# Choosing the experts ahead of both weighted products instead of between them

## The chip, the cores and the metric

The kernel runs on one core of a Trainium2 chip. The metric is the device time of one execution in microseconds. The kernel before the change took 275.15 us in the median of three runs (274.77 to 275.65).

## The reference

The input x has 16 sequences of 512 tokens of 128 values, 8192 tokens in all. Each token is normalised (layer norm without weights). From the normalised tokens two branches are computed and added to x:

```
xn  = layernorm(x)
q, k, v = xn @ w_q + b_q, xn @ w_k + b_k, xn @ w_v + b_v         # 16 heads of 8 values
scores  = q . k[s-3 .. s+3] / sqrt(8)                            # 7 neighbours, -inf beyond the ends
attn    = softmax(scores) ; a = sum over the window of attn * v  ; branch 1 = a @ w_o + b_o
logits  = xn @ Wg.T + bg                                         # 8 experts
top 2 experts of each token, g = softmax of their two logits
h_e     = gelu(xn @ W1_e.T) (64 values) ; branch 2 = 2 * sum over the top 2 of g_e * (h_e @ W2_e.T)
out = x + branch 1 + branch 2
```

## The kernel before, in words

**Tiling.** Partition p holds the 64 consecutive tokens 64p to 64p+63, so that the window of a token lies on its own partition, but for a halo of three tokens at each end, which is computed apart. The 64 positions are done in 8 groups of 8 positions (1024 tokens), each group in two halves (h = 0, 1) of 4 positions. All eight experts are computed for every token; the choice of the top two becomes a gate value per token and expert, zero for the experts not chosen, by which the hidden values are multiplied.

**Streams and rounds.** Each engine has its own instruction stream, written out by hand in Python; the order in that stream is the order of execution, and only semaphores tie the streams together. There is no planner. After a hand-written start (group 0 and part of the next ones) every stream runs `body(t)` for t = 1 to 7. Round t finishes the attention of group t, while the gates and the experts of group t + 1 and the projections of group t + 2 are under way, as far as these groups exist (`active`).

**VectorE's round** (`body` at L953): `products(t, 0)` multiplies queries with the seven keys into the buffer `prod0` (L847); `low_part(t + 2)` computes the low halves of the transposed input (L795); `products(t, 1)` fills `prod1`; `scores(t)` sums half 1's products over a head's 8 values (L854); `softmax(t)` ends in probabilities in the PSUM banks `qbank0` and `qbank1` (L950), with eight statistics of group t + 4 in between, in rounds 1 to 3 only (L718). Then `weighted(t, h)` multiplies probabilities with the seven values into `prod0` and `prod1` again (L908), one instruction of 3584 values on each partition per half. Between the two halves stands `choose(t + 2)` (L805 to L828): for each of the 8 positions the sorted logits (MAX8, L812), then their places (a value load and an index search, L819), the difference of the best two (L821), and two comparisons that make the selection masks (L826). The places of a group from the third on are kept in the last 64 columns of `qbank0`. `choose` is called by `body` for t + 2 = 3 to 7.

**Who uses what the edit moves.** TensorE's `attention_out(t, h)` (L1150 to L1170) sums the seven weighted products and turns them in 28 transpositions (L1167); it waits for `weighted(t, h)` by the semaphore `s_pv`. TensorE's order around it is:

```
experts_out(t, 0), experts_out(t, 1), hidden(t+1, chunks 0 to 5), attention_out(t, 0),
hidden(t+1, chunks 6, 7), transposes(t+3), [next round] attention_out(t, 1), project_out(t, 0),
scores_T(t+1), project_out(t, 1), scores(t+1), gates_T(t+2), project(t+3)
```

ScalarE copies the result of `attention_out` (L601), and then in its order the last expert chunks (L572), the queries of half 1, the exponential of the gates (L607) and the high part of the transposed input (L528), which `low_part` needs. Its copy of the next queries into `qbank0` (`q_in`, L589) waits for `weighted(t, 0)` (`s_pv`) and for `choose(t + 2)` (`s_top`). VectorE's `products(t + 1, h)` waits until `attention_out(t, h)` is done (`s_oT`), as it overwrites the same buffer. GpSimd starts the gating of hidden values of round t + 1 (`gated`, L453) when `choose(t + 2)` is done; it also finishes the statistics that VectorE has taken (`scale_group`, L371) and makes the gate values (`weigh`, L427 and L442).

Of the kernel before, what the change touches and what calls it, by code (L numbers as in the profile page):

```python
# [77 lines left out]
def past(n, least):  # L78

    return not isinstance(n, int) or n >= least  # L80


def active(n):

    return not isinstance(n, int) or 0 <= n < GROUPS


def projected(n, j):

    return n * GROUP + j + 1  # L90


def attention_and_experts(nc, x, w_proj, b_proj, w1, wo, bo, w2, const, out):
# [6 lines left out]
    with ExitStack() as ctx:  # L100
# [179 lines left out]
        def windows(place, first):  # L280

            a = KV[:, bass.ds(first + place, HALF), :]
            return bass.AP(a.tensor, a.offset, [list(a.ap[0]), [DIM, WINDOW], [1, HD]])

        def spread(a, *dims):

            return bass.AP(a.tensor, a.offset, [list(a.ap[0]), *map(list, dims)])
# [413 lines left out]
        def _(dve):  # L701
# [36 lines left out]
            def shift_row(i, rows, a, b):  # L738

                st6, n_mean, dif, rstd, shift = rows  # L740
                dve.wait_ge(s_pow, i + 1)
                nc.vector.scalar_tensor_tensor(shift[:, a:b], n_mean[:, a:b], -0.5, rstd[:, a:b], ALU.mult, ALU.mult)\
                    .then_inc(s_shift, 1)
# [47 lines left out]
            def low_part(n, b, halves=range(2)):  # L791
                for h in halves:
                    dve.wait_ge(s_xraw, 2 * n + h + 1)
                    rows = slice(h * HALF, (h + 1) * HALF)
                    nc.vector.tensor_tensor(x_lo[b][:, rows, :], turned(n)[h][:].rearrange("p (j n) -> p j n", n=P),  # L795
                                            x_hi[b][:, rows, :].bitcast(f32), ALU.subtract).then_inc(s_xlo, 1)
# [8 lines left out]
            def choose(n):  # L805

                def by_token(a):
                    return spread(a, [EXPERTS, GROUP], [1, EXPERTS])

                dve.wait_ge(s_qkv_sb, projected(n, GROUP - 1))  # L810
                for j in range(GROUP):
                    last = nc.vector.max(g_sorted[:, j, :], logit[n % 2][:, j, :])  # L812
                last.then_inc(s_sorted, 1)
                if past(n, 1):
                    dve.wait_ge(s_gexp, n)
                dve.wait_ge(s_sorted, n + 1)
                g_place = g_place_psum if n >= 2 else g_place_sb
                for j in range(GROUP):
                    last = nc.vector.max_index(g_place[:, j, :], g_sorted[:, j, :], logit[n % 2][:, j, :])  # L819
                last.then_inc(s_top, 1)  # L820
                nc.vector.tensor_tensor(g_dif[:], g_sorted[:, :, 1], g_sorted[:, :, 0], ALU.subtract).then_inc(s_top, 1)  # L821
                if past(n, 1):
                    dve.wait_ge(s_gate, n)
                dve.wait_ge(s_top, TOP_STEPS * n + 1)
                for k, sel in enumerate((g_sel1, g_sel2)):
                    nc.vector.tensor_tensor(by_token(sel[:]), by_token(expert),  # L826
                                            spread(g_place[:, 0, k:k + 1], [EXPERTS, GROUP], [0, EXPERTS]),
                                            ALU.is_equal).then_inc(s_top, 1)  # L828

            def products(t, h):  # L830

                if isinstance(t, int) and t == 0:

                    dve.wait_ge(s_halo_kv_sb, HALO)
                    if h == 1:
                        dve.wait_ge(s_qkv_sb, projected(1, REACH - 1))  # L840
                elif not active(t + 1) and h == 1:
                    dve.wait_ge(s_qkv_sb, projected(t + 1, 0))
                if past(t, 1):
                    dve.wait_ge(s_oT, 2 * t + h - 1)
                slot = t * GROUP + h * HALF
                dve.wait_ge(s_q, 2 * t + h + 1)
                nc.vector.tensor_tensor(  # L847
                    prod[h][:], spread(qbank[h][:, 0:1], [0, WINDOW], [1, HD]), windows(K0, slot),
                    ALU.mult).then_inc(s_qk, 1)

            def scores(t):

                dve.wait_ge(s_qk, 2 * t + 2)
                nc.vector.tensor_reduce(qbank[1][:, 0:HALF * WH],  # L854
                                        spread(prod[1][:, 0, 0:1], [HEAD_DIM, HALF * WH], [1, HEAD_DIM]),
                                        AX, ALU.add).then_inc(s_score[1], 1)
# [45 lines left out]
            def weighted(t, h, parts=1):  # L902

                dve.wait_ge(s_prob, 2 * t + h + 1)
                count = HALF // parts
                for first in range(0, HALF, count):
                    pairs = count * HEADS
                    last = nc.vector.tensor_tensor(  # L908
                        spread(prod[h][:, 0, first * DIM:first * DIM + 1],
                               [HD, WINDOW], [HEAD_DIM, pairs], [1, HEAD_DIM]),  # L910
                        spread(qbank[h][:, first * HEADS:first * HEADS + 1],
                               [HW, WINDOW], [1, pairs], [0, HEAD_DIM]),
                        spread(windows(V0, t * GROUP + h * HALF + first),
                               [DIM, WINDOW], [HEAD_DIM, pairs], [1, HEAD_DIM]),
                        ALU.mult)
                    if first + count < HALF:
                        last.then_inc(s_pv_part, 1)
                last.then_inc(s_pv, 1)
# [9 lines left out]
            def softmax(t):  # L928
                n = t + 4 if t > 0 else GROUPS
                scores_left(t)  # L930
                one_statistic(n, 0)
                for h in range(2):
                    maximum(t, h)
                    one_statistic(n, 2 * h + 1)
                    less_maximum(t, h)
                    one_statistic(n, 2 * h + 2)
                total(t, 0)
                one_statistic(n, 5)
                inverse(t, 0)
                one_statistic(n, 6)  # L940
                total(t, 1)
                probabilities(t, 0)
                inverse(t, 1)
                one_statistic(n, 7)
                probabilities(t, 1)
# [7 lines left out]
            def body(t, odd):  # L953
                products(t, 0)
                if t == 1:
                    shift_row(6, group_rows, 0, GROUP)
                if active(t + 2):
                    low_part(t + 2, odd)
                products(t, 1)
                scores(t)  # L960
                softmax(t)
                weighted(t, 0, parts=1 if active(t + 1) else LAST_PARTS)
                if active(t + 2):
                    choose(t + 2)
                weighted(t, 1, parts=1 if active(t + 1) else LAST_PARTS)

            half_statistics(0)
# [43 lines left out]
            for t in range(1, GROUPS):  # L1011
                body(t, t % 2)
# [244 lines left out]
LAST_PARTS = 4  # L1257
# [32 lines left out]
```

## Time and profile before

| | |
|---|---|
| median of 3 runs | 275.15 us (274.77 to 275.65) |
| the profiled execution | 275.66 us, its span 273.8 us |
| granted TensorE clock, mean of the span | 0.994 |
| busy: TensorE, VectorE, ScalarE, GpSimd | 92%, 94%, 61%, 53% |
| the chain that ended last | TensorE 68%, DMA 15%, VectorE 12% |
| VectorE: one weighted product over a half | 3.88 us |

The span is the time from the first instruction to the last in the trace; the time of a run has what lies around it on top. A share of busy time says how much of the span an engine was at work, and not whether others waited for it. The chain is followed back from the last instruction to what released each step. A group named L908 holds the instructions that line 908 issued. In a timeline, x28 means that 28 instructions of the kind were merged into one line; the start and the time of a merged line are those of the group. Below, "round t" is VectorE's `body(t)`; round 3 is weighted(3, 0) at 145 us and what belongs to it.

### The profile page before, as it was taken

What the parts mean: (1) busy time and instruction counts of PE and PEld (TensorE: products, weight loads), DVE (VectorE), ACT (ScalarE), POOL (GpSimd) and SP (SyncE); (2) the same over time, 40 slices, a digit from 0 to 9 for tenths busy, and PEclk for the clock granted to TensorE, in tenths of its full rate; (3) what the DMA queues carried; (4) which work ended last, traced back from release to release, by engine and by line L of the source; (5) the groups of instructions that cost most, each with busy time, mean ns of one, the idle gap of its engine ahead of it and who ended that gap; (6) DMA issues with size and microseconds to landing.
All of it is one profiled execution on the core that took longest, in us unless ns stands there. A gap on an engine that the chain in (4) does not pass through costs nothing.

```text
span 273.8 us, 5107 instructions
## 1 busy us (share of the span) xinstructions
PE 252.4 (92%) x1826; PEld 233.0 (85%) x1826; DVE 257.3 (94%) x513; ACT 167.3 (61%) x441; POOL 144.8 (53%) x174
## 2 busy tenths in 40 slices
PE   3988976999999999999999999999999999799595
PEld 3576866888999899988998899988998999699585
DVE  4979989999999999999999999999999999999992
ACT  1499985785469565867568756867554644453100
POOL 2634227921896289459935777037912594079000
PEclk9999999999999999999999999999999999999979
DMA  7644297003902850295027601490039202860102
GB/s 230 200 151 153 88 161 147 2 0 91 212 13 84 192 117 0 85 195 111 2 83 185 123 0 56 103 218 16 1 124 211 54 4 81 170 140 2 77 0 77
DMA packets 13399, 27.12 MB, mean 99 GB/s; under 512 B 1079, under 2 KB 2750, under 8 KB 13374
## 3 DMA queue, kind: packets, MB, share of 16 engines
q1 hardware_dynamic: 12940, 26.15, 39.4%
q10 hardware_dynamic: 434, 0.65, 0.7%
q8 instruction: 14, 0.23, 0.4%
q14 instruction: 11, 0.09, 0.1%
HBM read 22.34 MB, written 4.46 MB: 98 GB/s over the span
## 4 chain that ended last, share of the span: by engine, by line
PE 68%; DMA 15%; DVE 12%; POOL 2%; issue 1%; SPq 1%; ACT 0%; POOLq 0%; ACTq 0%; DVEq 0%
PE chain L1167 19%; PE ybank L1111 16%; PE front L1135 10%; DMA X<-in_x_dram 10%; PE front L1048 6%; PE chain L1092 5%; PE ybank L1175 4%; DMA spread_gates<-gates_dram 3%; PE chain L1135 3%; DVE prod L847 3%; DVE qbank L854 3%; PE front L1033 2%; PE chain L1048 2%; POOL hid L453 2%; DVE prod L908 2%; DMA gates_dram<-gT 2%
## 5 line engine op out<-in xcount | busy, mean ns | idle before, releaser
L453 POOL TENSOR_TENSOR hid<-hid,spread_gates 128x512 f32<-128x512 f32 x64 | 80.1, 1283 | 48.6 <-DMA spread_gates<-gates_dram 27.1
L847 DVE TENSOR_TENSOR prod<-qbank,KV 128x3584 f32<-128x3584 f32 x16 | 62.2, 3889 | 1.9 <-PE chain L1167 1.6
L908 DVE TENSOR_TENSOR prod<-qbank,KV 128x3584 f32<-128x3584 f32 (+1 forms) x22 | 62.3, 2864 | 0.0
L1111 PEld LDWEIGHTS ybank<-w_sb,hid 128*128 128x128 f32 x512 | 59.7, 192 | 0.7
L1111 PE MATMUL ybank<-w_sb,hid 128*128 128x128 f32 x512 | 59.7, 275 | 0.0
L1167 PE MATMUL chain<-const_sb,prod 128*128 128x128 f32 x448 | 53.4, 278 | 5.7 <-DVE prod L908 4.9
L1167 PEld LDWEIGHTS chain<-const_sb,prod 128*128 128x128 f32 x448 | 51.0, 144 | 8.0 <-DVE prod L908 4.0
L572 ACT ACTIVATE hid<-front 128x512 f32<-128x512 f32 x48 | 27.5, 594 | 8.2 <-PE front L1135 6.1
L854 DVE TENSOR_REDUCE qbank<-prod 128x448 f32<-128x3584 f32 x8 | 31.2, 3894 | 0.2
L601 ACT ACTIVATE oT_sb<-chain 128x512 f32<-128x512 f32 x16 | 9.6, 598 | 28.0 <-PE chain L1167 28.0
L1092 PE MATMUL chain<-const_sb,prod 128*128 128x128 f32 x192 | 22.7, 275 | 0.0
L1092 PEld LDWEIGHTS chain<-const_sb,prod 128*128 128x128 f32 x192 | 22.2, 192 | 0.1
L595 ACT ACTIVATE qbank<-qbank 128x448 f32<-128x448 f32 x16 | 8.4, 528 | 21.6 <-DVE qbank L890 21.2
L1135 PE MATMUL front<-x_hi,w_lo 128*128 128x512 f32 x48 | 20.6, 430 | 0.7 <-ACT hid L572 0.5
L408 POOL TENSOR_TENSOR group_rstd<-group_rstd,const_sb 128x8 f32<-128x8 f32 (+1 forms) x6 | 8.6, 1432 | 21.8 <-DVE group_rstd L735 21.8
L1048 PE MATMUL front<-wp_lo,x_hi 128*128 128x392 f32 x48 | 17.1, 356 | 3.0 <-DVE x_lo L795 1.7
L556 ACT ACTIVATE KV<-front 128x256 f32<-128x256 f32 x48 | 18.7, 389 | 1.4 <-PE front L1048 1.4
L511 ACT ACTIVATE xn<-X,group_shift,group_rstd 128x127 f32<-128x127 f32 x48 | 19.1, 513 | 0.0
L1135 PE MATMUL front<-x_lo,w_hi 128*128 128x512 f32 x48 | 19.1, 397 | 0.0
L1135 PE MATMUL front<-x_hi,w_hi 128*128 128x512 f32 x48 | 18.9, 394 | 0.0
L418 POOL TENSOR_TENSOR X<-X,oT_sb 128x512 f32<-128x512 f32 x14 | 17.7, 1282 | 0.0
L1175 PE MATMUL ybank<-w_out,oT_sb 128*128 128x128 f32 x128 | 16.8, 275 | 0.0
(146 smaller groups left out, 485.0 us busy)
## 6 DMA issues: line engine op xcount, KB each, us to landing
spread_gates<-gates_dram SPq DMA_DIRECT2D x32, 512.0 KB, 9.2
X<-in_x_dram SPq DMA_DIRECT2D x7, 512.0 KB, 3.5
out_dram<-X SPq DMA_DIRECT2D x7, 512.0 KB, 2.7
X<-in_x_dram SPq DMA_DIRECT2D x2, 256.0 KB, 4.1
out_dram<-X SPq DMA_DIRECT2D x2, 256.0 KB, 2.0
prod<-in_x_dram SPq DMA_DIRECT2D x2, 168.0 KB, 4.8
prod<-in_w_dram ACTq DMA_DIRECT2D x1, 256.0 KB, 5.6
w_sb<-in_w_dram SPq DMA_DIRECT2D x1, 256.0 KB, 3.8
```

What stands on the lines that cost most here:

```text
L453: nc.gpsimd.tensor_tensor(hid[:, i, :], hid[:, i, :], spread_gates[:, m, h * HD:(h + 1) * HD], ALU.mult).then_inc(s_hidg, 1)
L511: last = act.activation(xn[:, j, 0:FREE], X[:, bass.ds(n * GROUP + j, 1), 0:FREE], ACT.Identity, bias=shift[:, j:j + 1], scale=rstd[:, j:j ...
L572: act.activation(hid[:, i, :], rounds[i % 3][:], ACT.Gelu).then_inc(s_hid, 1)
L847: nc.vector.tensor_tensor(prod[h][:], spread(qbank[h][:, 0:1], [0, WINDOW], [1, HD]), windows(K0, slot), ALU.mult).then_inc(s_qk, 1)
L854: nc.vector.tensor_reduce(qbank[1][:, 0:HALF * WH], spread(prod[1][:, 0, 0:1], [HEAD_DIM, HALF * WH], [1, HEAD_DIM]), AX, ALU.add).then_in ...
L908: last = nc.vector.tensor_tensor(spread(prod[h][:, 0, first * DIM:first * DIM + 1], [HD, WINDOW], [HEAD_DIM, pairs], [1, HEAD_DIM]), sprea ...
L1048: last = nc.tensor.matmul(bank[:, 0:width], a, b[:, 0:width], start=i == 0, stop=i == 2)
L1092: last = nc.tensor.matmul(chain[0][:, c * P:(c + 1) * P], p, ident, is_transpose=True, start=d == 0, stop=d == HEAD_DIM - 1)
L1111: last = nc.tensor.matmul(ybank[h][:, j * DIM:(j + 1) * DIM], hid[:, h * CHUNKS + m, j * P:(j + 1) * P], w2_sb[:, m, :], start=False, stop ...
L1135: last = nc.tensor.matmul(rounds[i % 3][:], a[:, m * P:(m + 1) * P], c[:, h * HALF:(h + 1) * HALF, :], start=a is w1_lo, stop=a is w1_hi a ...
L1167: last = nc.tensor.matmul(chain[h][:, j * P:(j + 1) * P], prod[h][:, k, j * DIM:(j + 1) * DIM], ident, is_transpose=True, start=k == 0, st ...
L1175: last = nc.tensor.matmul(ybank[h][:, j * DIM:(j + 1) * DIM], oT_sb[h][:, j * P:(j + 1) * P], w_out[:], start=False, stop=True, skip_group ...
```

## The change

In VectorE's round the call of `choose(t + 2)` is moved up by one line: it now stands between `softmax(t)` and `weighted(t, 0)`, and the two weighted products follow each other. The hand-written start before round 1 isn't changed, nor is any other engine's stream, nor any wait.

```diff
--- before.py
+++ after.py
@@ -959,9 +959,9 @@
                 products(t, 1)
                 scores(t)
                 softmax(t)
-                weighted(t, 0, parts=1 if active(t + 1) else LAST_PARTS)
                 if active(t + 2):
                     choose(t + 2)
+                weighted(t, 0, parts=1 if active(t + 1) else LAST_PARTS)
                 weighted(t, 1, parts=1 if active(t + 1) else LAST_PARTS)
 
             half_statistics(0)
```

## Rows read from the trace of the kernel before

**Rows 1.** The page: busy us, share of the span, instructions of each engine.

```profile
PE 252.4 (92%) x1826; PEld 233.0 (85%) x1826; DVE 257.3 (94%) x513; ACT 167.3 (61%) x441; POOL 144.8 (53%) x174
```

**Rows 2.** Chain that ended last, in order of time: start us, us, what.

```profile
151.34 3.06 PE chain L1167 x28
...
218.82 3.90 DVE prod L847
```

**Rows 3.** Timeline of TensorE, round 3: start us, us, engine, line, operation, out<-in, count.

```profile
151.18 3.22 PE L1167 MATMUL chain<-const_sb,prod 128*128 128x128 f32 x28
154.16 0.47 PE L1135 MATMUL front<-x_hi,w_lo 128*128 128x512 f32 x1
...
157.04 3.22 PE L1167 MATMUL chain<-const_sb,prod 128*128 128x128 f32 x28
160.10 1.06 PE L1175 MATMUL ybank<-w_out,oT_sb 128*128 128x128 f32 x8
```

**Rows 4.** Timeline of VectorE, round 3 and the front of round 4.

```profile
145.26 3.88 DVE L908 TENSOR_TENSOR prod<-qbank,KV 128x3584 f32<-128x3584 f32 x1
149.06 0.64 DVE L812 MAX8 g_sorted<-logit 128x8 f32<-128x8 f32 x8
...
150.90 0.15 DVE L821 TENSOR_TENSOR g_dif<-g_sorted 128x8 f32<-128x8 f32 x1
...
151.36 3.88 DVE L908 TENSOR_TENSOR prod<-qbank,KV 128x3584 f32<-128x3584 f32 x1
155.16 3.88 DVE L847 TENSOR_TENSOR prod<-qbank,KV 128x3584 f32<-128x3584 f32 x1
158.96 1.29 DVE L795 TENSOR_TENSOR x_lo<-front,x_hi 128x512 fp32r<-128x512 f32 x2
160.30 3.89 DVE L847 TENSOR_TENSOR prod<-qbank,KV 128x3584 f32<-128x3584 f32 x1
```

**Rows 5.** Timeline of ScalarE, round 3.

```profile
143.01 0.24 ACT L562 ACTIVATE logit<-front 128x8 f32<-128x8 f32 x1
...
151.56 0.60 ACT L589 ACTIVATE qbank<-KV 128x512 f32<-128x512 f32 x1 [1.69 <-DVE g_sel L826]
...
154.44 0.60 ACT L601 ACTIVATE oT_sb<-chain 128x512 f32<-128x512 f32 x1 [0.79 <-PE chain L1167]
...
158.35 1.07 ACT L528 ACTIVATE x_hi<-front 128x512 fp32r<-128x512 f32 x2
```

**Rows 6.** Timeline of GpSimd, round 3.

```profile
147.03 0.20 POOL L371 TENSOR_TENSOR group_dif<-group_dif 128x8 f32<-128x8 f32 x1
...
151.53 5.02 POOL L453 TENSOR_TENSOR hid<-hid,spread_gates 128x512 f32<-128x512 f32 x4 [1.02 <-DVE g_sel L826]
```

**Rows 7.** Timelines of VectorE and TensorE, round 6, which has no choice.

```profile
232.90 7.68 DVE L908 TENSOR_TENSOR prod<-qbank,KV 128x3584 f32<-128x3584 f32 x2
...
236.93 3.25 PE L1167 MATMUL chain<-const_sb,prod 128*128 128x128 f32 x28 [1.41 <-DVE prod L908]
```

**Rows 8.** Timelines of VectorE and TensorE, rounds 1, 2 and 4: weighted(t,0), attention_out(t,0).

```profile
85.30 3.88 DVE L908 TENSOR_TENSOR prod<-qbank,KV 128x3584 f32<-128x3584 f32 x1
...
91.23 3.22 PE L1167 MATMUL chain<-const_sb,prod 128*128 128x128 f32 x28
...
115.27 3.89 DVE L908 TENSOR_TENSOR prod<-qbank,KV 128x3584 f32<-128x3584 f32 x1
...
121.22 3.22 PE L1167 MATMUL chain<-const_sb,prod 128*128 128x128 f32 x28
...
174.38 3.88 DVE L908 TENSOR_TENSOR prod<-qbank,KV 128x3584 f32<-128x3584 f32 x1
...
181.15 3.22 PE L1167 MATMUL chain<-const_sb,prod 128*128 128x128 f32 x28
```

**Rows 9.** Stretches: PE, PEld, DVE, ACT, POOL busy; PEclk, DMA share, GB/s.

```profile
121.22:151.18 29.96, 29.81 (x224) 28.02 (x222) 29.73 (x54) 20.79 (x55) 18.95 (x27) 1.00 0.44 106
236.90:260.50 23.60, 20.13 (x171) 19.56 (x171) 23.00 (x20) 8.97 (x15) 12.47 (x10) 1.00 0.37 89
```

## The prediction

> **What bounds the kernel now.** I read the page's busy table first. TensorE and VectorE are both above 90% of the span [rows 1], so an average can't say which of them sets the pace, and neither has room to give away. The chain of waits comes next: in rounds 1 to 5 it stays on TensorE piece after piece (one of its pieces stands in [rows 2]), and it passes to VectorE only at 218.82 us, in round 6, where no group is left to project. So in just the rounds that the edit touches the end is set by TensorE's own queue, with hardly a wait in it. Then the timelines of one round, number 3, engine by engine, to see how far behind that chain VectorE runs.
>
> TensorE in round 3: the half-0 transposition and sum of the weighted values (attention_out(3,0), L1167) starts at 151.18; the next piece, the last two expert chunks, starts at 154.16; the half-1 sum starts at 157.04 and its successor at 160.10 [rows 3]. VectorE in round 3: weighted(3,0) starts at 145.26, the choice at 149.06, weighted(3,1) at 151.36 [rows 4]. So the choice takes 151.36 - 149.06 = 2.30 us, and weighted(3,0), which TensorE needs at 151.18, is over at 145.26 + 3.88 = 149.14: 2 us of slack. That slack is what the edit spends.
>
> VectorE has no slack of its own behind it. Its low parts start at 158.96 and products(4,1) at 160.30 [rows 4]. ScalarE's copies that the low parts need run from 158.35, two in 1.07 us, so the first ends at about 158.95 [rows 5]; products(4,1) overwrites the buffer that attention_out(3,1) reads, and that is over at about 160.26, since what follows it in the queue was already started at 160.10 [rows 3]. Both edges are within 0.05 us. The two engines are thus coupled once per round: TensorE's half-0 sum, then (through ScalarE and through the half-1 sum) VectorE's products(t+1,1), then a round of VectorE work.
>
> **The change part by part.** Nothing is added or removed; in five rounds (t = 1 to 5) the 27 short VectorE instructions of one choice pass ahead of one 3.88 us product. No DMA is issued by it and no queue but VectorE's is reordered.
>
> *weighted(t,0) starts later by the choice's length.* Its new start in round 3 is 145.26 + 2.30 = 147.56. What TensorE then sees must be read where it really waits for this product, which is round 6: there weighted(6,0) starts at 232.90 and the first matmul of L1167 at 236.93, 4.03 us later [rows 7]. So in round 3 the first matmul can start at 147.56 + 4.03 = 151.59. It starts at 151.18 now: 0.41 us late. The stalled block is also a little longer, 3.25 us [rows 7] against 3.22 [rows 3], as the first weight load has nothing to hide behind. That makes 0.44 us for this stall. In round 1 the same sum is 85.30 + 2.30 + 4.03 = 91.63 against 91.23, in round 2 115.27 + 2.30 + 4.03 = 121.60 against 121.22: 0.40 and 0.38 [rows 8].
>
> *Does it add up over rounds?* A late half-0 sum moves ScalarE's copy of it, which starts at 154.44 right after the matmuls, then its expert copies and the copies of the transposed input at 158.35 [rows 5]; it moves the half-1 sum too. Both edges into VectorE are tight, so VectorE's products(t+1,1), and with it the next weighted(t+1,0), goes back by the same 0.4, while TensorE alone would have been back by 0.4 too. The next stall therefore comes on top of the last. With the 0.03 of the longer block each: 0.43 in round 1, 0.41 more in round 2, 0.44 more in round 3.
>
> *Rounds 4 and 5.* Here no more statistics of a later group are interleaved in the softmax, and VectorE is ahead: weighted(4,0) starts at 174.38, so 174.38 + 2.30 + 4.03 = 180.71, against a start of TensorE at 181.15 [rows 8]: 0.44 us of slack remains, and as both engines carry the same delay, no new stall. Round 5 has the same pattern (there are two such rounds). In an unstalled block the first weight load runs ahead of its matmul and so needs the product a little earlier than the matmul does; that takes part of the slack, and I take it that some is left.
>
> *Waits that the choice meets earlier.* It needs the last logits of its group; ScalarE writes them at 143.01 for 0.24 us [rows 5], 2.0 us ahead of its new start at 145.26. Now to those who wait for it: the copy of the queries into the bank (start 151.56) waits for both the product and the choice [rows 5]; the pair ends at the same time in either order, so it doesn't move, and I cost it at nothing. weighted(t,1) starts at 151.36 as before. GpSimd's gating of the next round, released by the choice, starts at 151.53 [rows 6] and may go up to 1 us earlier, but its consumer on TensorE, experts_out(4,0), stands behind the half-1 sum, the scores and a whole projection group in that queue: nothing either. products(t+1,0) needs the half-0 sum done: 151.59 + 3.25 (the block's length in [rows 7]) = 154.84 against 155.16 [rows 4], 0.3 us to spare; if that cover were gone it would be the same delay by another road.
>
> *The sum.* Delay = 0.43 + 0.41 + 0.44 + 0 + 0 = 1.28 us, carried unchanged through rounds 4 and 5, into products(6,1), where the chain passes from TensorE to VectorE at 218.82 [rows 2], and to the end. I take 1.3. The profiled execution took 275.66 us (a span of 273.8 and 1.9 around it) and becomes 277.0; it lies 0.5 above the median of the runs shown, 275.15, to which the difference is applied: 275.15 + 1.3 = **276.45 us**.
>
> *Bounds.* From below: only one stall of 0.4 counts, if VectorE has some slack that I don't see: +0.4. A gain is limited by TensorE's idle time in these rounds, 29.96 - 29.81 = 0.15 us in round 2 to 3 [rows 9], five times that: -0.75. From above: the stall hits all five rounds: 5 x 0.43 = +2.15. The value of 1.3 is nearest to the rows that show each edge.
>
> *A rule weighed against the rows.* Now the choice's subtraction (g_dif) starts at 150.90, 1.84 us behind the choice's start [rows 4]; moved, it starts at 145.26 + 1.84 = 147.10, and GpSimd runs a short operation from 147.03 for 0.20 us there [rows 6]. No row shows the two side by side. The Trainium skill, "SBUF — State Buffer", section "Who interferes with whom", says that a VectorE instruction with two SBUF inputs and a GpSimd instruction that reads SBUF exclude each other for the whole instruction. By that rule this one subtraction, the only instruction of the choice here with both inputs in SBUF, would be held until 147.23. By the one the sum stays at 1.3, by the other it grows as in the first rival.
>
> **The rivals.**
> - *Added hold of the subtraction.* GpSimd's operation that is under way at 147.10 ends at 147.23, so up to 0.13 us would be put on VectorE's path in each of rounds 1 to 3, where GpSimd is at its statistics: 3 x 0.13 = 0.4 on top, 1.7 in all, **276.85 us**. For: the two instructions would coincide. Against: GpSimd's spans are rough, and the operation may be over sooner.
> - *One stall only, no accumulation.* If VectorE could catch up between rounds, by 0.05 to 0.4 us of slack that hides in ScalarE's path, the delay stays near one stall: +0.4 to +0.6, **275.6 us**. Against it: VectorE shows nearly no idle time in rounds 1 to 3, and both edges are tight.
> - *All five rounds stall.* If the weight load ahead of the block needs the product over 0.44 us earlier than round 6 shows, rounds 4 and 5 stall too: +2.15, **277.3 us**. The slack of 0.44 in round 4 speaks against it.
> - *The other side, a gain.* The choice ends 3.8 us earlier, so GpSimd starts gating at most 1 us sooner and everything behind it (weights of the gates, their transposition on TensorE, their way through DRAM) could move. It gives time only where TensorE waits for it, and decides only if the product's later end costs less than that. Price: at most the 0.15 us of idle per round, 275.15 - 0.75 = **274.4 us**. For: GpSimd is released by the choice in round 3. Against: the rest of its chain hangs on an exponential that ScalarE reaches in its own order, and the chain of waits has no GpSimd piece in rounds 1 to 5.
>
> TensorE's clock: it is at full speed, 2.4 GHz, in round 6 too, where the engine stood idle for 3.5 of 23.6 us [rows 9]; stalls of 0.4 us will not lower it, and I give that no chance of its own.
>
> **How the numbers follow.** Chances: the forecast 0.62, the added hold 0.13, five stalls 0.05, one stall or none that counts 0.14, the gain 0.06. The likeliest case by itself has 276.1 to 276.8. Medians of this kernel's runs spread from 274.77 to 275.65, so up to 0.3% (0.8 us) can't be told from no change: slower means above 276.0. The forecast case gives it nearly always, the one-stall case does not: slower 0.77, same 0.17, faster 0.06. The range is 275.6 to 277.2.
>
> **What would show it.** In the changed profile: the L1167 blocks of rounds 1, 2 and 3 preceded by idle time on TensorE ended by the product L908, some 0.2 to 0.4 us each, and none in rounds 4 and 5; the rounds 1 to 2 and 2 to 3 at about 30.4 us from one half-0 block to the next instead of 29.96, and 3 to 4 less; the choice still 2.30 us long (2.4 or more would speak for the hold); q's copy at the same distance behind. I am wrong if these blocks start without a wait, if products(t+1,1) doesn't move with them, or if the choice waits for something at its new place.

## The result, and the profile after

The changed kernel took 277.02 us in the median of six runs (276.23 to 277.59), the kernel before 275.02 in six runs beside it (274.77 to 275.69). The ratio is 1.0053 with a 95% interval of 1.0027 to 1.0079: slower by 0.5%, or 1.5 us (0.7 to 2.2). The ratio is estimated from the runs together with its interval and isn't the quotient of the medians, which lie 2.0 us apart; differences given below with a range are worked out from such ratios. The forecast was 276.45 us, +1.3, with a range up to 277.2. The direction came as forecast, and so did the mechanism in the main; one term of the sum, the stall of round 1, was too small, and second traces of both kernels show why.

The page of the changed kernel shows at once that the chain has changed hands. This is its chain by engine; before, TensorE had 68% and VectorE 12%:

```profile
DVE 46%; PE 40%; ACT 7%; issue 5%; DMA 1%; DVEq 0%; ACTq 0%
```

Part of that shift lies in the front of this execution. In rounds 1 to 3, where the chain stayed on TensorE before [rows 2], it now passes through VectorE. In order of time (start, us, what):

```profile
147.79 0.34 DVE g_sel L826 x2
148.14 3.81 DVE prod L908
151.95 0.14 issue
152.09 3.25 PE chain L1167 x28
```

The choice is followed by weighted(3,0), and TensorE's half-0 block starts 0.14 us behind the product's end. VectorE's timeline for the same stretch answers [rows 4]:

```profile
145.75 0.64 DVE L812 MAX8 g_sorted<-logit 128x8 f32<-128x8 f32 x8
...
147.59 0.20 DVE L821 TENSOR_TENSOR g_dif<-g_sorted 128x8 f32<-128x8 f32 x1
147.78 0.35 DVE L826 TENSOR_TENSOR g_sel<-const_sb,qbank 128x64 f32<-128x64 f32 x2
148.05 7.68 DVE L908 TENSOR_TENSOR prod<-qbank,KV 128x3584 f32<-128x3584 f32 x2
155.65 3.88 DVE L847 TENSOR_TENSOR prod<-qbank,KV 128x3584 f32<-128x3584 f32 x1
159.91 1.29 DVE L795 TENSOR_TENSOR x_lo<-front,x_hi 128x512 fp32r<-128x512 f32 x2 [0.37 <-ACT x_hi L528]
161.24 3.89 DVE L847 TENSOR_TENSOR prod<-qbank,KV 128x3584 f32<-128x3584 f32 x1
```

The choice is 148.05 - 145.75 = 2.30 us long as before; both weighted products follow in one merged line. New is the bracket at 159.91: VectorE now waits 0.37 us for ScalarE's transposed input, which is late because TensorE's half-0 block was. TensorE's timeline has the other half of the loop, and answers [rows 3, 8]:

```profile
91.23 3.25 PE L1167 MATMUL chain<-const_sb,prod 128*128 128x128 f32 x28 [0.52 <-DVE prod L908]
...
121.66 3.25 PE L1167 MATMUL chain<-const_sb,prod 128*128 128x128 f32 x28 [0.27 <-DVE prod L908]
...
152.09 3.25 PE L1167 MATMUL chain<-const_sb,prod 128*128 128x128 f32 x28 [0.27 <-DVE prod L908]
...
182.09 3.22 PE L1167 MATMUL chain<-const_sb,prod 128*128 128x128 f32 x28
```

Rounds 1, 2 and 3 have a stalled block of 3.25 us; round 4 has an unstalled one of 3.22. The copy of the queries waits for the product now instead of the choice, at the same distance [rows 5]:

```profile
152.02 0.60 ACT L589 ACTIVATE qbank<-KV 128x512 f32<-128x512 f32 x1 [1.68 <-DVE prod L908]
```

The stretches from one half-0 block to the next show where the time went. The columns are those of [rows 9]; the second number is the length, the third TensorE's busy time:

```profile
61.22:91.23 30.01, 29.14 (x219) 27.51 (x220) 29.86 (x55) 18.62 (x52) 20.67 (x28) 1.00 0.41 103
91.23:121.66 30.43, 30.01 (x223) 27.95 (x223) 29.87 (x54) 20.82 (x56) 18.95 (x27) 1.00 0.46 112
121.66:152.09 30.43, 30.00 (x223) 27.95 (x223) 29.87 (x54) 20.81 (x56) 19.16 (x28) 1.00 0.41 100
152.09:182.09 30.00, 29.85 (x223) 28.08 (x224) 29.24 (x46) 21.25 (x56) 15.30 (x16) 1.00 0.34 85
182.09:212.03 29.94, 29.79 (x223) 28.03 (x222) 28.86 (x46) 17.75 (x48) 15.92 (x17) 1.00 0.39 97
```

Against 29.96 before, two rounds are 30.43, the others unchanged. The clock is at its full level (2.4 GHz) in all of them. The surprise is in the first line: from round 0 to round 1 it is 30.01 us, and before it was 29.33:

```profile
61.90:91.23 29.33, 28.99 (x220) 27.60 (x221) 28.47 (x53) 18.54 (x51) 19.54 (x28) 1.00 0.42 104
```

That is 0.68 more, not the 0.43 of the forecast. The spans of this pair of traces don't show it by themselves, as two other differences nearly cancel each other: the changed kernel's execution came out of its front 0.7 us earlier on TensorE, and lost as much at its end, where the merged last blocks ran at a lower clock. More traces of both kernels settle both ends.

### The profile page after: what moved, and what is told of

The parts are those of the page before. It is cut to its first block, busy times and chain, and to the rows that moved or that the text cites. A ratio compares the mean times of both kernels' runs of the same rounds, so it can differ in the third digit from the quotient of the medians.

```text
span 275.4 us, 5107 instructions
## 1 busy us (share of the span) xinstructions
PE 254.1 (92%) x1826; PEld 235.4 (85%) x1826; DVE 258.1 (94%) x513; ACT 167.7 (61%) x441; POOL 144.8 (53%) x174
## 4 chain that ended last, share of the span: by engine, by line
DVE 46%; PE 40%; ACT 7%; issue 5%; DMA 1%; DVEq 0%; ACTq 0%
PE chain L1167 17%; DVE prod L847 8%; DVE prod L908 7%; DVE qbank L854 6%; PE ybank L1111 5%; PE front L1135 5%; PE front L1048 3%; DVE qbank L890 3%; DVE smax L884 2%; DVE qbank L950 2%; DVE ssum L895 2%; DVE srec L900 2%; PE ybank L1175 2%; PE chain L1092 2%; PE front L1033 2%
## 5 line engine op out<-in xcount | busy, mean ns | idle before, releaser
L1167 PE MATMUL chain<-const_sb,prod 128*128 128x128 f32 x448 | 54.2, 281 | 6.7 <-DVE prod L908 6.0
L1167 PEld LDWEIGHTS chain<-const_sb,prod 128*128 128x128 f32 x448 | 51.8, 146 | 9.4 <-issue 4.1
L1092 PE MATMUL chain<-const_sb,prod 128*128 128x128 f32 x192 | 22.8, 275 | 0.0
L1092 PEld LDWEIGHTS chain<-const_sb,prod 128*128 128x128 f32 x192 | 22.2, 193 | 0.1
L1048 PE MATMUL front<-wp_lo,x_hi 128*128 128x392 f32 x48 | 17.7, 369 | 3.0 <-DVE x_lo L795 1.7
L1048 PE MATMUL front<-wp_hi,x_hi 128*128 128x392 f32 x48 | 16.8, 350 | 0.0
```

What stands on the lines that cost most here:

```text
L1048: last = nc.tensor.matmul(bank[:, 0:width], a, b[:, 0:width], start=i == 0, stop=i == 2)
L1092: last = nc.tensor.matmul(chain[0][:, c * P:(c + 1) * P], p, ident, is_transpose=True, start=d == 0, stop=d == HEAD_DIM - 1)
L1167: last = nc.tensor.matmul(chain[h][:, j * P:(j + 1) * P], prod[h][:, k, j * DIM:(j + 1) * DIM], ident, is_transpose=True, start=k == 0, st ...
```

## The experiments

All times are compared with runs of the kernel before on the same chip, beside them. "D to B" is a length read in the trace of each kernel: from the start of products(1,1) on VectorE (D) to the half-0 block of round 1 on TensorE (B).

| kernel | median us (runs) | before beside it | ratio, 95% interval | D to B |
|---|---|---|---|---|
| before, first trace | 275.15 (3) | | | 20.85 |
| before again | 275.26 (12) | 275.22 | 1.0009, 0.9987 to 1.0031 | 20.27 |
| before, third trace | 274.83 (1) | 275.14 | | 20.28 |
| changed | 277.02 (6) | 275.02 | 1.0053, 1.0027 to 1.0079 | 21.26 |
| changed again | 277.63 (7) | 275.22 | 1.0071, 1.0046 to 1.0095 | 21.26 |
| moved in rounds 1 to 3 | 277.35 (6) | 275.22 | 1.0067, 1.0042 to 1.0092 | 21.26 |
| moved in rounds 4, 5 | 275.10 (12) | 275.22 | 0.9999, 0.9976 to 1.0022 | 20.29 |
| moved in round 1 | 275.89 (12) | 275.40 | 1.0022, 1.0000 to 1.0043 | 21.25 |
| moved in round 3 | 275.41 (12) | 275.40 | 1.0003, 0.9980 to 1.0025 | 20.26 |
| 80% of the choice moved | 275.75 (12) | 275.40 | 1.0018, 0.9993 to 1.0043 | 20.76 |
| changed, stall filled | 275.79 (12) | 275.40 | 1.0014, 0.9990 to 1.0039 | 21.25 |
| before, chunk ahead in round 6 | 275.36 (10) | 275.14 | 0.9999, 0.9977 to 1.0021 | 20.33 |
| the same, and one chunk deferred in round 5 | 274.72 (12) | 275.14 | 0.9968, 0.9945 to 0.9991 | 20.28 |
| subtraction early | 275.03 (1) | 275.14 | | 20.20 |

### Both kernels again

> The kernel before, unchanged, run as one of the compared kernels: it shows how far two measurements of the same program differ, and gives a second trace of its front and its end. Both theories: 0 +- 0.4 us against the kernel before. From one TensorE half-0 block (attention_out(t,0), L1167) to the next 29.97 us in rounds 1 to 4. If front and end vary by themselves, the time ahead of the block of round 0 and the time from the last half-0 block to the end differ from those of the first trace by some tenths of a microsecond.

> The changed kernel, unchanged. Adding-up theory (one stall of about 0.43 us in each of rounds 1 to 3, carried on): +1.3 us, the blocks of rounds 1 to 2 and 2 to 3 at 30.4 us, 3 to 4 and 4 to 5 at 30.0. Rival (the edit also costs in the last rounds, about +2 us as the difference of the medians of six runs suggests): weighted(7,0) in the trace more than 1.5 us later than before when counted from products(1,1).

> The kernel before once more, for its front alone. If the round-1 term of the sum depends on the front: from products(1,1) on VectorE to the half-0 block of round 1 on TensorE it has 20.3 us where TensorE did not wait for the gates' way through DRAM in the front, 20.85 where it did; the changed order needs 21.25, so that the stall is 1.0 or 0.4.

Neither kernel was edited. The times agree with the first measurement; the changed kernel is again slower, by 2.0 us (1.3 to 2.6). The traces settle the front. In the first trace of the kernel before, TensorE waited for GpSimd, which had itself waited for the gates on their way through DRAM. This is TensorE's timeline there:

```profile
48.08 0.50 PE L1108 MATMUL ybank<-bias_r,ones_r 128*128 128x512 f32 x1 [1.79 <-POOL hid L453]
```

and this in the second execution of the same program, where the gates had landed in time and the block follows without a wait:

```profile
47.26 0.43 PE L1108 MATMUL ybank<-bias_r,ones_r 128*128 128x512 f32 x1
```

So in the first trace TensorE came out of the front late, and VectorE, which doesn't wait for these gates there, was ahead of it; its wait of 0.68 us for TensorE at products(1,0) took only a part of that back. In the second trace, VectorE's products(1,1) and TensorE's half-0 block of round 1 stand like this, each in its own timeline:

```profile
71.25 3.88 DVE L847 TENSOR_TENSOR prod<-qbank,KV 128x3584 f32<-128x3584 f32 x1
```

```profile
91.52 3.22 PE L1167 MATMUL chain<-const_sb,prod 128*128 128x128 f32 x28
```

D to B is 20.27 here and 20.28 in the third trace, against 20.85 in the first. Wherever the choice stands ahead in round 1 it is 21.25 or 21.26, which is the 14.92 + 2.30 + 4.03 = 21.25 us of VectorE's own path. The stall of round 1 is the difference: 0.4 us against the first trace, 1.0 against the second and third. These are the two lines in the second trace of the changed kernel:

```profile
71.39 3.88 DVE L847 TENSOR_TENSOR prod<-qbank,KV 128x3584 f32<-128x3584 f32 x1
```

```profile
92.65 3.25 PE L1167 MATMUL chain<-const_sb,prod 128*128 128x128 f32 x28 [0.81 <-DVE prod L908]
```

Counted on TensorE alone, from the block of round 0 to that of round 1, all eight traces with the old order in round 1 have 29.30 to 29.36 us, and the changed kernel has 30.01 in its first trace and 92.65 - 62.37 = 30.28 in its second: stalls of 0.7 and 1.0. Its first execution had a front between the two kinds: products(1,1) starts 8.75 us behind the block of round 0, against 8.48 in the first trace of before and 9.03 and 9.04 in the other two.

The second and third traces of before also differ from the first behind the block: products(2,1) starts 9.54 and 9.53 us after it there, against 9.12 in the first. So in rounds 1 and 2 of those executions VectorE was late by itself and not held by TensorE.

From products(1,1) to weighted(7,0) the changed kernel needed 190.37 and 190.39 us in its two traces, the kernel before 189.05, 188.37 and 188.69. So the mark of 1.5 us that the rival had been given is passed against the second and third and not against the first, but not for the rival's reason, a cost in the last rounds: from the block of round 3 to weighted(7,0) it is 108.25 us (259.43 - 151.18) before and 108.25 (260.34 - 152.09) after.

### Which rounds cost

The edit is shown against the changed kernel, for rounds 1 to 3; the other three have another condition in both places.

```diff
-                if active(t + 2):
+                if active(t + 2) and t <= 3:          # or t >= 4, t == 1, t == 3
                     choose(t + 2)
                 weighted(t, 0, parts=1 if active(t + 1) else LAST_PARTS)
+                if active(t + 2) and not (t <= 3):
+                    choose(t + 2)
                 weighted(t, 1, parts=1 if active(t + 1) else LAST_PARTS)
```

> The choice stands ahead of both weighted products only in rounds 1 to 3, and between them in rounds 4 and 5. Adding-up theory: the whole cost, +1.3 us, the same as the changed kernel. Rival (each moved choice costs the same, 2.0/5 = 0.4 us): +1.2 us too, but only with the next run at +0.8; rival (only one stall counts): +0.4.

> The choice stands ahead of both only in rounds 4 and 5. Adding-up theory with slack: VectorE is 0.44 us ahead there, so no stall and 0 us (+- 0.4) against the kernel before. Rival (each moved choice costs): +0.8 us and idle time before L1167 in rounds 4 and 5.

> The choice stands ahead of both weighted products in round 1 alone. Theory (the stall of a round is VectorE's start of products(t,1) plus 14.92 + 2.30 + 4.03 = 21.25 us, less TensorE's own arrival; in round 1 VectorE's start depends on the front of the execution, and the old order has 2 us of slack that hides it): one stall, of 0.4 us where the front is as in the first trace and of about 1.0 where it is as in the second trace of the kernel before; kept to the end; products(1,1) to the half-0 block of round 1 = 21.25 us; +0.4 to +1.1 us, more likely +0.9. Rival (every stall is 0.43 us): +0.4.

> The choice stands ahead of both weighted products in round 3 alone, far from the front. Theory: one stall of 0.44 us, block of round 2 to block of round 3 at 30.38 us, then 30.0, +0.45 us at the end. Rival (each place costs as much as in round 1): the same as the run with round 1 alone.

Rounds 1 to 3 carry the whole cost (+1.8 us, against +2.0 for the changed kernel beside it) and rounds 4 and 5 none that shows (0.0, -0.7 to +0.6): the two intervals don't touch. The +0.8 of a cost per moved choice is ruled out. Round 1 alone gives +0.6 us (0 to 1.2); round 2 was not moved alone, so that the stalls add up rests on the stretches, and on the +1.8 us of three rounds against the +0.6 of one. The trace with round 1 alone moved has the large stall and nothing behind it:

```profile
91.76 3.25 PE L1169 MATMUL chain<-const_sb,prod 128*128 128x128 f32 x28 [0.82 <-DVE prod L908]
...
121.78 3.22 PE L1169 MATMUL chain<-const_sb,prod 128*128 128x128 f32 x28
...
151.77 3.22 PE L1169 MATMUL chain<-const_sb,prod 128*128 128x128 f32 x28
```

Round 3 alone can't be told from zero by its time (-0.6 to +0.7); by its trace it costs what was expected, a stall with 151.65 - 121.28 = 30.37 us from block to block against the 29.95 to 29.99 of an unmoved round:

```profile
104.97 0.33 PE L1150 MATMUL chain<-const_sb,gates 128*128 128x128 f32 x1 [0.41 <-POOL gates L442]
...
151.65 3.25 PE L1169 MATMUL chain<-const_sb,prod 128*128 128x128 f32 x28 [0.27 <-DVE prod L908]
```

The first of these lines is a wait of another kind, in round 2, for gates that GpSimd computed late because its gated hidden values had waited for a transfer. It is in three traces in which round 1 was not moved and in none of those of the changed kernel, whose TensorE is later at that point. The eight traces with the old order in round 1 have 29.95 to 30.69 us from the block of round 1 to that of round 2, 30.28 in the mean; with round 1 alone moved it is 121.78 - 91.76 = 30.02. So the stall of round 1 seems to take the place of some 0.3 us of other waiting in the average execution, and its net cost would be about 0.7 us, near the measured +0.6. This is an estimate from one execution of each kernel, and it wasn't tested by itself.

### How much of the choice can go ahead

```diff
                 if active(t + 2):
-                    choose(t + 2)
+                    find(t + 2)           # sorted logits and places, 24 instructions
                 weighted(t, 0, parts=1 if active(t + 1) else LAST_PARTS)
+                if active(t + 2):
+                    mark(t + 2)           # the difference and the two comparisons
                 weighted(t, 1, parts=1 if active(t + 1) else LAST_PARTS)
```

> Only the sorted logits and their places (MAX8, value load and search, 1.84 us) stand ahead of both weighted products in rounds 1 to 5; the difference and the two comparisons stay between them. Theory (slack of 2.30 - 0.42 = 1.88 us in a steady round): no stall in rounds 2 to 5, TensorE's blocks at 29.97 to 30.0 us; in round 1 the excess over VectorE's late front, 0 to 0.6 us; in all 0 to +0.6 against +1.3 to +1.9 of the changed kernel. Rival (the cost goes with the share of the choice that is moved, 80%): +1.3 us.

+0.5 us (-0.2 to +1.2), less than the changed kernel's +1.5 to +2.0. The time alone leaves the rival's +1.3 just outside; the timeline of TensorE decides:

```profile
91.06 3.25 PE L1176 MATMUL chain<-const_sb,prod 128*128 128x128 f32 x28
...
121.07 3.22 PE L1176 MATMUL chain<-const_sb,prod 128*128 128x128 f32 x28
...
151.02 3.22 PE L1176 MATMUL chain<-const_sb,prod 128*128 128x128 f32 x28
```

Round 1 has the 3.25 us of a stalled block, and D to B of 20.76, half a microsecond over the 20.27 of the kernel before; rounds 2 and 3 have unstalled blocks at 30.01 and 29.95 us. With 1.84 us moved ahead and 1.88 us of slack there is no stall in rounds 2 and 3; with 2.30 there is. A cost in every round that goes with the share of the choice that is moved is ruled out by the trace.

### Filling the stall

In rounds 1 to 3 of the changed kernel, one expert chunk goes ahead of the block on TensorE, and ScalarE follows.

```diff
# TensorE
+                ahead = 7 if t <= 3 else 6
                 if active(u):
-                    hidden(u, 1 - odd, range(0, 6))
+                    hidden(u, 1 - odd, range(0, ahead))
                 attention_out(t, 0)
                 if active(u):
-                    hidden(u, 1 - odd, (6, 7))
+                    hidden(u, 1 - odd, range(ahead, 8))
# ScalarE: range(0, 4) ahead of q_in(t + 1, 0), range(4, 7) behind it, (7,) behind attention_in(t, 0)
```

> The changed kernel, and in rounds 1 to 3 TensorE computes the seventh expert chunk (0.71 us) ahead of the half-0 block instead of behind it; ScalarE takes its fourth chunk ahead of the copy of the queries and its seventh ahead of the block's result. Theory: the stall of 0.42 is filled with work that has to be done anyway, no idle time before L1167 in rounds 2 and 3, TensorE's half-0 blocks there 29.97 us apart again; in round 1 up to 0.3 us remains; in all 0 to +0.4 against the kernel before. Rival (VectorE is the bound of the changed order by itself, not its lateness at this one block): still +1.3 or more.

+0.4 us (-0.3 to +1.1) instead of +1.5 to +2.0. The waits of TensorE from 58 to 262 us (who waited for whom, us in total, times, longest) name the product twice, and these are rounds 6 and 7:

```profile
PE chain L1167 <- DVE prod L908: 4.9, 2, 3.5
PE front L1033 <- ACT hid L572: 1.4, 4, 0.3
```

VectorE works in the changed order here, and yet most of the time is back: from products(1,1) to weighted(7,0) it is 188.84 us in this trace, against 188.37 and 188.69 before and 190.37 in the changed kernel. So VectorE's amount of work is not the bound; its lateness at this one block was. The second line names a new wait: the transpositions of x (L1033) wait 0.34 us for ScalarE in each of rounds 1 to 3. It costs nothing that can be read from block to block, as these lengths are 121.52 - 91.40 = 30.12 and 29.95 us.

### The subtraction beside GpSimd

```diff
                 dve.wait_ge(s_sorted, n + 1)
+                nc.vector.tensor_tensor(g_dif[:], ...SUBTRACT...)
                 for j in range(GROUP):
                     last = nc.vector.max_index(...)
                 last.then_inc(s_top, 1)
-                nc.vector.tensor_tensor(g_dif[:], ...SUBTRACT...)
...
-                dve.wait_ge(s_top, TOP_STEPS * n + 1)
+                dve.wait_ge(s_top, TOP_STEPS * n + 2)
```

The last two lines keep the comparisons behind the search of the places, which is now the second step and not the first.

> The order of the kernel before, but inside the choice the subtraction (both inputs in SBUF) stands behind the sorted logits and ahead of the places. In rounds 1 to 3 it then starts about 0.75 us behind the choice's start, at 89.8, 119.8 and 149.8 us, while GpSimd is in a power of 1.65 us that reads SBUF (148.58 to 150.23 in round 3). If the two engines exclude each other for the whole instruction: the subtraction, or the places behind it, is held until that power ends, and the choice of rounds 1 to 3 takes 0.3 to 0.5 us longer than 2.30, that of rounds 4 and 5, beside which GpSimd is idle, does not. If not: 2.30 us, or a little less, in all five.

VectorE's timeline has the choice of round 3 from its start to the product behind it, with GpSimd in its power (an exponentiation) at the subtraction, and the subtraction of round 4, with GpSimd idle:

```profile
148.70 0.63 DVE L812 MAX8 g_sorted<-logit 128x8 f32<-128x8 f32 x8
149.43 0.18 DVE L817 TENSOR_TENSOR g_dif<-g_sorted 128x8 f32<-128x8 f32 x1
...
151.09 3.88 DVE L908 TENSOR_TENSOR prod<-qbank,KV 128x3584 f32<-128x3584 f32 x1
...
178.49 0.17 DVE L817 TENSOR_TENSOR g_dif<-g_sorted 128x8 f32<-128x8 f32 x1
```

and this is GpSimd's in round 3, the power being the second of the two merged operations:

```profile
147.96 1.92 POOL L371 TENSOR_TENSOR group_rstd<-group_rstd,const_sb 128x8 f32<-128x8 f32 x2
```

From 149.43 the power had 0.45 us left, to 149.88, and the next instruction of VectorE began at 149.53. So the subtraction wasn't held until the power's end. The choice takes 2.39 or 2.40 us in this order, in rounds 1 to 3 as in rounds 4 and 5, where GpSimd is idle. That is 0.09 more than in the old order, which neither theory expected; being the same in all five rounds it isn't GpSimd's doing, and its cause stays open. In the changed kernel the subtraction did stretch beside a short GpSimd operation, to 0.19 or 0.20 us in rounds 1 to 3 against 0.15 in rounds 4 and 5, and that didn't lengthen the choice.

### A version that beats both

The profile of before has two other waits, in rounds 5 and 6: TensorE's own chunks stand ahead of the half-1 blocks for which VectorE waits 0.56 and 0.36 us.

```diff
+                ahead = 7 if t == 6 else 6
                 if active(u):
-                    hidden(u, 1 - odd, range(0, 6))
+                    hidden(u, 1 - odd, range(0, ahead))
                 attention_out(t, 0)
                 if active(u):
-                    hidden(u, 1 - odd, (6, 7))
+                    hidden(u, 1 - odd, range(ahead, 7 if t == 5 else 8))
# next round, second kernel alone
                 attention_out(t - 1, 1)
+                if t == 6:
+                    hidden(t, odd, (7,))
```

ScalarE's order follows in both. In the first kernel the 7 if t == 5 is left out.

> The kernel before, and in round 6 alone TensorE computes the seventh expert chunk ahead of the half-0 block (it idles 1.41 us there for weighted(6,0)), ScalarE in step. Theory: the half-0 block stays where VectorE puts it, the half-1 block starts 3.8 instead of 4.5 us behind it, and products(7,1) loses its wait of 0.36 us: -0.36 us. Rival (round 6 is bound by VectorE throughout): 0.

> As the last one, and in round 5 the eighth expert chunk goes behind the half-1 block on TensorE (and behind the copies of both halves on ScalarE), so that products(6,1) doesn't wait 0.56 us for that block. Theory: -0.56 and -0.36, together -0.9 us against the kernel before, the time that would beat both kernels. Rival (the late chunk and two more table loads on ScalarE are late for the experts of round 6): 0 or slower, with TensorE waiting at L1111 or L1108 for GpSimd's L453.

The two edits together have a ratio of 0.9968 (0.9945 to 0.9991), -0.9 us (-1.5 to -0.2), as expected; the medians are only 0.4 us apart. The trace has the gain ahead of the last round: from the block of round 3 to weighted(7,0) it is 258.89 - 151.76 = 107.13 us, against 108.20 to 108.29 in the three traces of before. VectorE's two products of rounds 6 and 7 now follow each other without a bracket:

```profile
214.95 7.69 DVE L849 TENSOR_TENSOR prod<-qbank,KV 128x3584 f32<-128x3584 f32 x2
...
240.42 7.68 DVE L849 TENSOR_TENSOR prod<-qbank,KV 128x3584 f32<-128x3584 f32 x2
```

The first edit alone gave nothing measurable (-0.6 to +0.6 us). In its trace the wait of 0.36 us is gone and weighted(7,0) starts 258.38 - 70.15 = 188.23 us behind products(1,1), 0.46 sooner than in the third trace of before (188.69), but the merged last blocks of TensorE took 8.83 us, where the third trace of before has 8.03. In both of these kernels the last blocks took that long (8.83 and 9.04). The granted clock was 0.50 for some 6.8 us around them in both, where the third trace of before has 3.4. Whether the longer idle time ahead of them (3.72 against 3.50 us) brings that about, or chance, two traces can't tell: the first trace of the changed kernel has as long a stretch behind 3.51 us. Of the first edit's ten runs the seven with a mean granted clock of 0.988 took 275.65 us in the mean and the three with 0.994 or more 274.52, so its gain may be there and be lost in the last round; that is too few runs to show it.

## Why the prediction was right, and which term was too small

- *The choice is 2.30 us long and meets no wait at its new place.* Right: 2.30 or 2.31 in all rounds.
- *4.03 us from the product's start to the first matmul, read in round 6.* Right: 152.09 - 148.05 = 4.04 in round 3.
- *A stall in each of rounds 1 to 3, adding up, none in 4 and 5.* Right, shown by the rounds moved one set at a time and by the stretches: +0.44 and +0.47 us in rounds 2 and 3, where the forecast had 0.41 and 0.44, then +0.03. The idle time ahead of these two blocks is 0.27 us, within the 0.2 to 0.4 that were forecast.
- *The stall of round 1, 0.43 us.* This step failed. It was worked out from the starts of weighted(1,0) and of TensorE's block in one execution [rows 8], and that execution's front was unusual: TensorE had lost 1.79 us to the gates. In all seven other traces of kernels with the old order in round 1, D to B is 20.2 to 20.3; with the 20.27 of the second trace the term is 21.25 - 20.27 = 0.98. The changed kernel's block of round 1 has 0.52 and 0.81 us of idle time ahead of it in its two traces, more than the 0.4 that were forecast. The sum of the stalls is then 1.0 + 0.44 + 0.47 = 1.9 us. The measured +1.5 (0.7 to 2.2) and +2.0 (1.3 to 2.6) hold 1.9 both, and they hold the 1.3 of the forecast too (the second only just); the traces decide. That +1.5 is so near to the forecast is in part luck: the waits of TensorE for GpSimd in round 2 that the late block covers, an estimated 0.3 us, were not in the sum at all and work against the term that was too small.
- *VectorE has no slack of its own behind the block.* Read in round 3 of the first trace, and right there. In rounds 1 and 2 of the second and third traces products(2,1) comes 0.4 us later than TensorE would allow (9.54 and 9.53 us behind the block, against 9.12): the same lateness as in the last point.
- *The end carries the delay unchanged.* Right up to weighted(7,0). Behind it the first traces of before and after differ by another 0.69 us, which goes with the granted clock and is no part of the change. These are the stretches of before:

```profile
260.00:265.00 5.00, 4.42 (x26) 4.08 (x27) 5.00 (x6) 0.00 (x0) 0.00 (x0) 0.71 0.00 0
265.00:270.00 5.00, 5.00 (x44) 5.00 (x44) 2.77 (x4) 1.20 (x2) 0.00 (x0) 0.95 0.00 0
```

and of after:

```profile
260.00:265.00 5.00, 3.53 (x17) 3.53 (x18) 5.00 (x6) 0.00 (x0) 0.00 (x0) 0.50 0.00 0
265.00:270.00 5.00, 5.00 (x39) 5.00 (x38) 3.40 (x4) 0.60 (x1) 0.00 (x0) 0.82 0.00 0
```

The clock's column (0.71 and 0.95 against 0.50 and 0.82) goes with last blocks of 8.23 and 8.92 us. Read by the half microsecond, the granted clock is 0.50 (1.2 GHz) for about 3.4 us in the first of these traces and about 6.8 us in the second, around or behind the 3.5 us of idle time ahead of the blocks, and 1.00 outside. In second traces of both kernels the blocks took 7.97 us each, though the clock was at 1.00 all through them before and at 0.50 for 3.4 us, from their start, after: these blocks follow weighted(7,0) and (7,1) part by part, and so may make good a slow stretch that is over early, which was not tested. So the 1.6 us between the spans of the first pair is -0.41 of front, +1.32 of stalls and +0.69 of end.
- *The added hold of the subtraction.* It fell: the choice isn't longer in the changed kernel, and the experiment that put the subtraction beside the long operation found no hold. The rule of the Trainium skill ("SBUF — State Buffer", "Who interferes with whom"), that two SBUF inputs on VectorE and a reading GpSimd instruction exclude each other for the whole instruction, is not borne out for this pair: 0.18 us beside the power, 0.17 beside an idle GpSimd. Beside the short operation the subtraction stretches by 0.04 or 0.05 us, so the two do meet there, but not at the price of the rule. The measurement decides here.
- *One stall only; all five; a gain.* The first fell with the two stretches of 30.43 us, the second with the unstalled blocks of rounds 4 and 5 and their 0.0 us, the last with both measurements of the changed kernel.

## What to carry to other kernels

An instruction moved ahead of another on an engine costs its length less the slack of what it delays, and the slack is to be read at the consumer, engine by engine and round by round: here moving 2.30 us against 1.88 of slack cost 0.44 to 0.47 us in each of rounds 2 and 3, moving 1.84 us cost nothing in the same rounds, and in rounds 4 and 5, where the slack was larger, the whole choice cost nothing. Two engines that wait for each other once per round turn such a lateness into one that adds up. A slack that is read next to a front with a transfer in it belongs to one execution, so a second trace is worth having before it is put into a sum.

## What was not expected of the hardware

The same program came out of its front differently from one execution to the next: products(1,1) started at 70.15 to 71.25 us in three traces of the kernel before, and the gates' way through DRAM held TensorE for 1.79 us in one of them and not at all in the other two. And in the last round, behind 3.5 us of idle TensorE, 56 equal matmuls took 7.97 to 8.92 us in different executions of the two kernels. A stretch at half the clock stands there in 13 of the 14 traces, about 3.4 us long where the blocks took 7.97 to 8.23 us, and about 6.8 us long where they took 8.8 us or more; the second trace of before has none.
